# Projecting two tiles ahead of scoring instead of one, in a layered local-attention network on one core

## Chip, cores and metric

One Trainium2 chip, one of its cores. The time is the device time of one execution in microseconds, the median of several runs; less is better. Where durations of single instructions are given, they come from one profiled execution.

## What is computed

Input x is 2048 tokens of 128 channels. First comes a recurrent time mix with two heads and a layer norm; the change doesn't touch it. Then come six layers, and the change is in these:

```python
for i in range(6):                      # DIM 128, HEADS 16, DIM_HEAD 64, WINDOW 32, DIM_INNER 341
    x = attn_layer(shift_tokens(x), Wqkv[i], ...) + x
    x = ffn_layer(shift_tokens(x), ...) + x
...
q, k, v = split(shift_tokens(x) @ Wqkv)             # 3 x 1024 columns
q, k = rotary(l2norm(q) * q_scale), rotary(l2norm(k) * k_scale)
attn = softmax(mask(q @ k.T * 8))       # blocks of 32 tokens see their own and the block before
x = (attn @ v) @ Wo + x
...
a, gate = split(layernorm(shift_tokens(x)) @ W1 + b1)
x = (a * gelu(gate)) @ W2 + b2 + x
```

`shift_tokens` takes half of the channels from the token before. A last layer norm closes the program. All of it is float32.

## The kernel before

The 2048 tokens are 16 tiles of 128, and the six layers make 96 tiles in a row (`STEPS`), numbered through. A step s of the loop works on several tiles at once, one stage for each: p (before: p = s+1) is projected, normed and rotated; a = s is scored; b = s-1 is mixed with its values and goes through the output projection; and once in two steps a pair of older tiles goes through the FFN. `norm` and `down` (the FFN's second half) are in odd steps, `up` (its first half) is in even ones. The variable h counts these pairs.

Each of the five engines runs its own list, written out by hand in the functions `step` under `@block.tensor`, `@block.vector`, `@block.scalar` and `@block.gpsimd`, and in order. They meet at semaphores only: `after(engine, semaphore, count)` and `wait_ge` wait, `then_inc` counts up. `stand_alone` puts an increment in between so that a wait stands alone. The first steps and the last are written out one by one, and the middle is a loop over pairs of steps.

TensorE (PE) has in a step, in this order: the transposes of the probabilities of b; the projection of the queries of p into `bank_a` (tensor `proj_a`) and of the keys into `bank_b` (`proj_b`); the transposes of the rotated queries of a; the mix of b, 64 small products of `p_t` with `v_win`, which count `mixed`; the transposes of the rotated keys; those of `heads_out`; the scores of a; the projection of the values of p, again into `bank_a`; the FFN's second half and the centring (odd steps) or the transposes of the normed tokens (even steps); the output projection; and in even steps the FFN's first half, whose results lie in `bank_b` and in half of `bank_t` (`turn`).

ScalarE (ACT) squares queries and keys, copies transposes out of PSUM, applies gelu and the exponential, and copies the values of p from `bank_a` to `v_tok` (tensor `val`). VectorE (DVE) sums the squares, takes the inverse root in nine small operations, scales to `unit`, divides, takes the maxima and subtracts them. GpSimd (POOL) makes the rotation: `across`, `along` and their sum `rotated`, and the shifted input `shift_a`.

The values need another layout: row groups of 32 tokens, each with the group before it. SP makes it with 16 copies from SBUF to SBUF for each tile, in `spread(m, odd)`. These lines set its place; they are the same before and after:

```python
now, old = v_tok[odd], v_tok[1 - odd]       # two val buffers
sp.wait_ge(v_laid, m + 1)                   # ACT has copied the values of tile m
after(sp, mixed, 2 * (m - 1))               # tile m - 2 has been mixed: its v_win buffer is free
...
act.wait_ge(v_projected, 2 * p + 2)         # ACT, ahead of its copy to v_tok:
after(act, v_spread, 256 * p)               # all copies of tiles 0 to p - 1 have landed
...
pe.wait_ge(v_spread, 256 * b + 256)         # PE, ahead of the mix of b
...
after(pe, v_laid, p)                        # PE, ahead of the queries: bank_a has been copied
```

The weights of the next layer are loaded by SP too, between the spreads, when their last user of the layer before is done.

## Time and profile before

| | us |
|---|---|
| median of 3 runs | 2007.84 (2001.0 to 2007.87) |
| the profiled execution | 2001.63 |
| its span, first to last instruction | 1999.8 |
| TensorE busy | 1771.6 (89%) |
| VectorE busy | 1543.1 (77%) |
| GpSimd busy | 1454.8 (73%) |
| ScalarE busy | 1156.1 (58%) |
| mean granted TensorE clock | 0.975 of full speed |

Busy shares are means over the span. The layers take all but the first 200 us or so and the last 15. Instructions that issue a DMA aren't counted as busy, so SP has no row in this table; its issues show in a timeline only. An engine's idle time is written in brackets behind the instruction that ended it, with the one that it waited for.

### The profile page before, as it was taken

To read this page: it belongs to the slowest core of one execution; us is meant where nothing else is said; L and a number is where in the kernel's file an instruction comes from. 1 tells how busy PE (TensorE), PEld (TensorE's weight loads), DVE (VectorE), ACT (ScalarE), POOL (GpSimd) and SP (SyncE) were. 2 spreads that over 40 slices of the span, in tenths; PEclk is the share of its full clock that TensorE was granted. 3 is DMA by queue.
4 is the path that set the end of the run, shared out by engine and by line. 5 is a ranking of instruction groups with operands and counts; after the bars stand their busy time and mean duration, and the time that the engine had idled before them with its cause. 6 is when DMAs were issued, how large, how long until landed. Compare 5 with 4: busy or idle time off the path is not lost. (4 is left out here: it accounts for less than half of the span.)

```text
span 1999.8 us, 85355 instructions
## 1 busy us (share of the span) xinstructions
PE 1771.6 (89%) x34184; PEld 1277.4 (64%) x34184; DVE 1543.1 (77%) x2729; ACT 1156.1 (58%) x1966; POOL 1454.8 (73%) x967
## 2 busy tenths in 40 slices
PE   7764789999999999999999999999999999999995
PEld 3453466666666666666666666666666666666664
DVE  4774798778878877788788777887887788778864
ACT  2311456666666666666666666666666666666663
POOL 3221787787788778877887787778777877887771
PEclk9985899999999999999999999999999999999998
DMA  4000222223232223222223322233222232322220
GB/s 151 2 3 1 56 63 57 64 60 84 66 74 58 54 55 94 63 68 58 63 56 85 76 67 55 52 81 81 62 58 62 61 86 63 74 60 52 55 63 22
DMA packets 93581, 123.43 MB, mean 62 GB/s; under 512 B 27760, under 2 KB 41808, under 8 KB 93392
## 3 DMA queue, kind: packets, MB, share of 16 engines
q1 hardware_dynamic: 93232, 122.42, 24.3%
q8 instruction: 46, 0.75, 0.2%
q10 hardware_dynamic: 288, 0.13, 0.0%
q14 instruction: 15, 0.12, 0.0%
HBM read 20.74 MB, written 1.05 MB: 11 GB/s over the span
## 5 line engine op out<-in xcount | busy, mean ns | idle before, releaser
L999 POOL TENSOR_TENSOR across<-unit,turns 128x1024 f32<-128x1024 f32 x192 | 497.4, 2591 | 275.5 <-issue 265.6
L1006 POOL TENSOR_TENSOR rotated<-along,across 128x1024 f32<-128x1024 f32 x192 | 495.7, 2582 | 14.2
L1155 DVE TENSOR_REDUCE sums<-squares 128x16 f32<-128x1024 f32 x192 | 234.0, 1219 | 177.9 <-ACT squares L1054 177.7
L1246 PE MATMUL turn<-identity,rotated 128*128 128x128 f32 x1536 | 204.7, 276 | 35.5 <-POOL rotated L1006 34.3
L1246 PEld LDWEIGHTS turn<-identity,rotated 128*128 128x128 f32 x1536 | 172.3, 141 | 98.0 <-issue 82.5
L1032 POOL TENSOR_TENSOR along<-unit,turns 128x1024 f32<-128x1024 f32 x96 | 228.0, 2375 | 0.0
L1350 PE MATMUL proj_a<-w_qkv,shift_a 128*128 128x512 f32 x384 | 189.5, 616 | 36.3 <-DVE unit L1180 30.1
L1114 ACT COPY val<-proj_a 128x1024 f32<-128x1024 f32 x96 | 97.2, 1012 | 180.7 <-PE proj_a L1350 180.7
L1379 PE MATMUL att<-o_t,w_o 128*128 128x128 f32 x1536 | 188.9, 277 | 0.0
L1278 PE MATMUL proj_a<-w_qkv,shift_a 128*128 128x512 f32 x384 | 184.4, 603 | 5.0 <-POOL shift_a L989 3.7
L1379 PEld LDWEIGHTS att<-o_t,w_o 128*128 128x128 f32 x1536 | 181.0, 193 | 1.0 <-issue 1.0
L1089 ACT COPY k_t<-turn 128x512 f32<-128x512 f32 x192 | 103.2, 589 | 134.5 <-PE turn L1246 134.5
L1293 PE MATMUL proj_b<-w_qkv,shift_a 128*128 128x512 f32 x384 | 180.9, 593 | 0.0
L1233 DVE TENSOR_TENSOR along<-unit,turns 128x1024 f32<-128x1024 f32 x96 | 165.7, 1726 | 0.0
L1054 ACT ACTIVATE squares<-proj_a 128x1024 f32<-128x1024 f32 x96 | 98.2, 1023 | 115.8 <-PE proj_a L1278 115.8
L1312 PE MATMUL att<-v_win,p_t 64*32 64x64 f32 x12288 | 154.2, 225 | 0.8 <-ACT p_t L1074 0.8
L1338 PEld LDWEIGHTS turn<-k_t,q_t 64*32 64x32 f32 x12288 | 128.3, 105 | 41.4 <-issue 41.1
L1074 ACT COPY p_t<-att 128x512 f32<-128x512 f32 x192 | 103.1, 589 | 89.0 <-PE att L1246 89.0
L1312 PEld LDWEIGHTS att<-v_win,p_t 64*32 64x32 f32 x12288 | 135.6, 105 | 20.1 <-issue 16.9
L1161 DVE TENSOR_TENSOR heads_out<-att,inv_mass 128x512 f32<-128x512 f32 x192 | 123.6, 686 | 31.4 <-PE att L1312 31.4
L1338 PE MATMUL turn<-k_t,q_t 64*32 64x64 f32 x12288 | 144.2, 225 | 0.0
L1172 DVE TENSOR_TENSOR logits<-turn,row_max 128x512 f32<-128x512 f32 x192 | 132.8, 692 | 6.7
(201 smaller groups left out, 3366.2 us busy)
## 6 DMA issues: line engine op xcount, KB each, us to landing
v_win<-val SPq DMA_DIRECT2D x1536, 64.0 KB, 2.0
w_qkv<-wqkv_dram SPq DMA_DIRECT2D x18, 512.0 KB, 3.9
w_o<-wo_dram SPq DMA_DIRECT2D x6, 512.0 KB, 4.7
where<-positions_dram SPq DMA_DIRECT2D x1, 2048.0 KB, 10.7
w_ffn<-ffn_dram SPq DMA_DIRECT2D x12, 170.5 KB, 2.3
w_ffn<-ffn_dram SPq DMA_DIRECT2D x6, 192.0 KB, 2.3
x_tok<-x_dram SPq DMA_DIRECT2D x4, 256.0 KB, 4.2
out_dram<-final SPq DMA_DIRECT2D x4, 256.0 KB, 2.4
```

The lines of the kernel that those rows point to most:

```text
L999: pool.tensor_tensor(a[:, :, ::-1, :], u, table, ALU.mult).then_inc(acrossed[j], 1)
L1006: pool.tensor_tensor(rotated[j][:, :, :], along[j][:, :, :], across[j][:, :, :], ALU.add).then_inc(rotated_in[j], 1)
L1032: pool.tensor_tensor(along[0][:, :, :], unit[0][:, :, :], turns[mine][:, 0, :].unsqueeze(1).broadcast_to([128, HEADS, HEAD]), ALU.mult).th ...
L1155: dve.tensor_reduce(sums[:, j, :], squares[j][:, :, :], AX.X, ALU.add).then_inc(summed[j], 1)
L1233: dve.tensor_tensor(along[1][:, :, :], unit[1][:, :, :], turns[mine][:, 2, :].unsqueeze(1).broadcast_to([128, HEADS, HEAD]), ALU.mult).the ...
L1246: mm = pe.transpose(bank[:, TILE * (i % 4):TILE * (i % 4) + TILE], buffer[:, TILE * i:TILE * i + TILE], identity[:, :])
L1278: mm = pe.matmul(bank_a[:, half, :], shift_a[mine][:, :], w_qkv[:, 512 * half:512 * half + 512], start=True, stop=True)
L1293: mm = pe.matmul(bank_b[:, half, :], shift_a[mine][:, :], w_qkv[:, base:base + 512], start=True, stop=True)
L1312: mm = pe.matmul(bank_s[WINDOW * w:WINDOW * w + WINDOW, par, HEAD * a_:HEAD * a_ + HEAD], p_t[rows, a_, WINDOW * w:WINDOW * w + WINDOW], v ...
L1338: mm = pe.matmul(bank_t[WINDOW * w:WINDOW * w + WINDOW, par, HEAD * a_:HEAD * a_ + HEAD], q_t[rows, a_, WINDOW * w:WINDOW * w + WINDOW], k ...
L1350: pe.matmul(bank_a[:, par, :].rearrange("p (a e) -> p a e", a=PAIRS), shift_a[mine][:, :], values[:, par, :, :], start=True, stop=True).th ...
L1379: mm = pe.matmul(bank_s[:, 0, 0:TILE], w_o[:, a_, :], o_t[:, a_, :], start=(a_ == 0), stop=(a_ == PAIRS - 1))
```

## The change

Step s now projects tile s+2 while it still scores tile s: p = s+2 on all engines, and the loop begins one step earlier (-2), with one round of two steps less. `rotated` has a pair of buffers for each parity of the tile. The projection of the queries leaves its place after the transposes of the probabilities; it is now that of tile s+3 and stands at the step's end, behind the output projection and ahead of the FFN's first half. ACT's square and DVE's sum of the query's squares go to the front of the next step. POOL's shifted input runs one tile further ahead, and in SP's list the loads of the next layer's weights stand between the spreads of other tiles.

```diff
-        rotated = [sb(f"rotated{i}", [128, HEADS, HEAD]) for i in range(2)]
+        rotated = [[sb(f"rotated{i}_{k}", [128, HEADS, HEAD]) for i in range(2)] for k in range(2)]
...
-        FIRST, ROUNDS = 7, 44
+        FIRST, ROUNDS = 7, 43
...
-            return {"p": 0 <= s + 1 < STEPS, "a": 0 <= s < STEPS, "b": 0 <= s - 1 < STEPS, "next": 0 <= s + 2 < STEPS,
+            return {"p": 0 <= s + 2 < STEPS, "a": 0 <= s < STEPS, "b": 0 <= s - 1 < STEPS, "next": 0 <= s + 3 < STEPS,
...
-            for s in range(-1, FIRST):
+            for s in range(-2, FIRST):
...
                     load_when(load_projection, k_projected, first, layer, 1)
+                    spread(first - 2, 0)
                     load_when(load_projection, v_projected, 2 * first, layer, 2)
                     spread(first - 1, 1)
                     spread(first, 0)
+                    spread(first + 1, 1)
...
-                    after(pool, (q_turned, k_turned)[j], 2 * p)
-                    pool.tensor_tensor(rotated[j][:, :, :], along[j][:, :, :], across[j][:, :, :],
+                    after(pool, (q_turned, k_turned)[j], 2 * (p - 1))
+                    pool.tensor_tensor(rotated[odd][j][:, :, :], along[j][:, :, :], across[j][:, :, :],
...
-                        shift_input(s + 2, odd, h - 4 if odd else h - 3)
+                        shift_input(s + 3, 1 - odd, h - 3)
...
-                    p, a, b, mine = s + 1, s, s - 1, 1 - odd
+                    p, a, b, mine = s + 2, s, s - 1, 1 - odd
...
+                    if live["p"]:
+                        square(0)
                     if live["down"]:
...
-                        square(0)
                         square(1)
...
-                        act.copy(v_tok[mine][:, :, :, :], bank_a[:, :, :].rearrange("p a (h e) -> p a h e", e=HEAD))\
+                        act.copy(v_tok[odd][:, :, :, :], bank_a[:, :, :].rearrange("p a (h e) -> p a h e", e=HEAD))\
...
+                        sum_squares(0)
                     if live["b"]:
...
-                        sum_squares(0)
                         sum_squares(1)
...
+                def project_queries(m, parity):
+                    pe.wait_ge(shifted, 2 * m + 2)
+                    pe.wait_ge(q_in, (layer_of(m) + 1) * 16)
+                    after(pe, v_laid, m)
+                    stand_alone(pe, passed)
+                    for half in range(2):
+                        mm = pe.matmul(bank_a[:, half, :], shift_a[parity][:, :], w_qkv[:, 512 * half:512 * half + 512],
+                                       start=True, stop=True)
+                    mm.then_inc(q_projected, 1)
...
                     if live["p"]:
+                        pe.wait_ge(k_in, (layer_of(p) + 1) * 16)
                         pe.wait_ge(shifted, 2 * p + 2)
-                        pe.wait_ge(q_in, (layer_of(p) + 1) * 16)
-                        after(pe, v_laid, p)
-                        stand_alone(pe, passed)
-                        for half in range(2):
-                            mm = pe.matmul(bank_a[:, half, :], shift_a[mine][:, :], w_qkv[:, 512 * half:512 * half + 512],
-                                           start=True, stop=True)
-                        mm.then_inc(q_projected, 1)
-                    if live["p"]:
-                        pe.wait_ge(k_in, (layer_of(p) + 1) * 16)
                         after(pe, united[1], p)
                         if odd:
...
-                        transposes(bank_t[:, 0, :], rotated_flat[0], 0, q_turned)
+                        transposes(bank_t[:, 0, :], rotated_flat[odd][0], 0, q_turned)
...
                         mm.then_inc(attended, 1)
+                    if live["next"]:
+                        project_queries(s + 3, mine)
                     if live["up"]:
...
+                project_queries(0, 0)
                 run(pe, step)
```

PE, at the end of an even step (s) and the start of the next, odd one; before:

```order
L1379 MATMUL att<-o_t,w_o 128x128 x3
L1262 MATMUL proj_b<-normed,w_ffn 128x256 [waits normed_f]
L1262 MATMUL proj_b<-normed,w_ffn 128x256 x3
L1262 MATMUL turn<-normed,w_ffn 85x256 [waits centred]
L1262 MATMUL turn<-normed,w_ffn 85x256
L1246 MATMUL att<-identity,probs 128x128 [waits weighed,xb_ready]
L1246 MATMUL att<-identity,probs 128x128 x7
L1278 MATMUL proj_a<-w_qkv,shift_a 128x512 [waits v_laid,shifted,q_in]
L1278 MATMUL proj_a<-w_qkv,shift_a 128x512
L1293 MATMUL proj_b<-w_qkv,shift_a 128x512 [waits gated,k_in,k_united]
L1293 MATMUL proj_b<-w_qkv,shift_a 128x512
```

and with the change:

```order
L1386 MATMUL att<-o_t,w_o 128x128 x3
L1266 MATMUL proj_a<-w_qkv,shift_a 128x512 [waits v_laid,shifted,q_in]
L1266 MATMUL proj_a<-w_qkv,shift_a 128x512
L1277 MATMUL proj_b<-normed,w_ffn 128x256 [waits normed_f]
L1277 MATMUL proj_b<-normed,w_ffn 128x256 x3
L1277 MATMUL turn<-normed,w_ffn 85x256 [waits centred]
L1277 MATMUL turn<-normed,w_ffn 85x256
L1251 MATMUL att<-identity,probs 128x128 [waits weighed,xb_ready]
L1251 MATMUL att<-identity,probs 128x128 x7
L1300 MATMUL proj_b<-w_qkv,shift_a 128x512 [waits gated,k_united,k_in,shifted]
L1300 MATMUL proj_b<-w_qkv,shift_a 128x512
```

The query projection (two instructions into `proj_a`) has moved ahead of the FFN's first half, and the keys' projection now follows the transposes of the probabilities directly; it keeps its wait for `gated`.

DVE at the same place, from the input of the FFN to the sums of squares of the next step; before:

```order
L1223 TENSOR_TENSOR xb<-att,xa 128x128 [waits attended]
L1233 TENSOR_TENSOR along<-unit,turns 128x1024 [waits k_rotated,table_made,k_united]
L1187 TENSOR_REDUCE mass<-probs 128x16 [waits mass_inverted,weighed]
L1191 RECIPROCAL inv_mass<-mass 128x16 [waits scaled_out,massed]
L1196 SCALAR_TENSOR_TENSOR hidden<-proj_b,w_ffn,gelu 128x256 [waits gelued] x2
L1196 SCALAR_TENSOR_TENSOR hidden<-turn,w_ffn,gelu 85x256 [waits gelued]
L1155 TENSOR_REDUCE sums<-squares 128x16 [waits rooted,q_squared]
L1155 TENSOR_REDUCE sums<-squares 128x16 [waits rooted,k_squared]
```

and with the change:

```order
L1228 TENSOR_TENSOR xb<-att,xa 128x128 [waits attended]
L1238 TENSOR_TENSOR along<-unit,turns 128x1024 [waits k_rotated,table_made,k_united]
L1159 TENSOR_REDUCE sums<-squares 128x16 [waits rooted,q_squared]
L1193 TENSOR_REDUCE mass<-probs 128x16 [waits mass_inverted,weighed]
L1197 RECIPROCAL inv_mass<-mass 128x16 [waits scaled_out,massed]
L1202 SCALAR_TENSOR_TENSOR hidden<-proj_b,w_ffn,gelu 128x256 [waits gelued] x2
L1202 SCALAR_TENSOR_TENSOR hidden<-turn,w_ffn,gelu 85x256 [waits gelued]
L1159 TENSOR_REDUCE sums<-squares 128x16 [waits rooted,k_squared]
```

The sum for the queries now stands ahead of the mass, its reciprocal and the three products `hidden`.

ACT at the same place, from the copy of the values to the squares; before:

```order
L1114 COPY val<-proj_a 128x1024 [waits v_spread,v_projected]
L1061 ACTIVATE probs<-logits 128x8x64 [waits massed,p_turned,centred]
L1122 ACTIVATE normed<-att,w_ffn 128x256 [waits up_in,norm_turned]
L1061 ACTIVATE probs<-logits 128x8x64 [waits massed,p_turned,centred]
L1068 ACT_TABLE_LOAD [waits widened]
L1068 ACTIVATE gelu<-proj_b,w_ffn 128x256 [waits down_in]
L1068 ACTIVATE gelu<-proj_b,w_ffn 128x256 [waits widened]
L1068 ACTIVATE gelu<-turn,w_ffn 85x256 [waits widened]
L1074 COPY p_t<-att 128x512 [waits mixed,p_turned] x2
L1054 ACTIVATE squares<-proj_a 128x1024 [waits q_summed,q_projected]
L1054 ACTIVATE squares<-proj_b 128x1024 [waits k_summed,k_projected]
```

and with the change:

```order
L1118 COPY val<-proj_a 128x1024 [waits v_spread,v_projected]
L1064 ACTIVATE probs<-logits 128x8x64 [waits massed,p_turned,centred]
L1126 ACTIVATE normed<-att,w_ffn 128x256 [waits up_in,norm_turned]
L1064 ACTIVATE probs<-logits 128x8x64 [waits massed,p_turned,centred]
L1057 ACTIVATE squares<-proj_a 128x1024 [waits q_summed,q_projected]
L1073 ACT_TABLE_LOAD [waits widened]
L1073 ACTIVATE gelu<-proj_b,w_ffn 128x256 [waits down_in]
L1073 ACTIVATE gelu<-proj_b,w_ffn 128x256 [waits widened]
L1073 ACTIVATE gelu<-turn,w_ffn 85x256 [waits widened]
L1079 COPY p_t<-att 128x512 [waits mixed,p_turned] x2
L1057 ACTIVATE squares<-proj_b 128x1024 [waits k_summed,k_projected]
```

The first of the two squares has moved ahead of the gelus; the copy to `val`, with its wait for `v_spread`, stands where it stood, ahead of both exponentials, but it is the copy of tile s+2 now.

## Rows read from the trace of the kernel before

**Rows 1.** Busy time of each engine in two steps: stretch, length, engines, clock, DMA.
```profile
1008.56:1044.99 36.43, 33.91 (x660) 24.71 (x661) 29.32 (x52) 23.11 (x39) 29.23 (x20) 1.00 0.24 58
```

**Rows 2.** PE's waits over the whole program: total us, times, longest.
```profile
PE turn L1246 <- POOL rotated L1006: 34.3, 51, 1.9
PE proj_a L1350 <- DVE unit L1180: 30.1, 90, 0.5
PE att L1246 <- issue: 27.9, 45, 0.6
```

**Rows 3.** PE's timeline over two steps: start, us, engine, line, operation, idle before.
```profile
1008.56 1.06 PE L1246 MATMUL att<-identity,probs 128*128 128x128 f32 x8 [0.62 <-issue]
...
1013.86 1.59 PE L1312 MATMUL att<-v_win,p_t 64*32 64x64 f32 x128
...
1020.28 1.96 PE L1350 MATMUL proj_a<-w_qkv,shift_a 128*128 128x512 f32 x4 [0.23 <-DVE unit L1180]
...
1024.40 1.99 PE L1262 MATMUL proj_b<-normed,w_ffn 128*128 128x256 f32 x8 [0.16 <-ACT normed L1122]
...
1027.10 1.04 PE L1246 MATMUL att<-identity,probs 128*128 128x128 f32 x8
1027.97 1.88 PE L1278 MATMUL proj_a<-w_qkv,shift_a 128*128 128x512 f32 x4
1029.69 1.88 PE L1293 MATMUL proj_b<-w_qkv,shift_a 128*128 128x512 f32 x4
...
1032.37 1.62 PE L1312 MATMUL att<-v_win,p_t 64*32 64x64 f32 x128
...
1038.88 1.96 PE L1350 MATMUL proj_a<-w_qkv,shift_a 128*128 128x512 f32 x4 [0.41 <-DVE unit L1180]
...
1042.42 1.95 PE L1379 MATMUL att<-o_t,w_o 128*128 128x128 f32 x16
1044.99 1.06 PE L1246 MATMUL att<-identity,probs 128*128 128x128 f32 x8 [0.62 <-issue]
```

**Rows 4.** SP's timeline of one spread and the next one's start; DMA landing times.
```profile
1023.60 0.52 SPq L945 DMA_DIRECT2D v_win<-val  x1
...
1033.03 0.59 SPq L948 DMA_DIRECT2D v_win<-val  x1
1042.21 0.51 SPq L945 DMA_DIRECT2D v_win<-val  x1
...
DMA to landing us min/median/max: 1.9/2.0/4.0
```

**Rows 5.** ACT's timeline, the copy to `val` in the even step.
```profile
1022.35 1.01 ACT L1114 COPY val<-proj_a 128x1024 f32<-128x1024 f32 x1 [1.73 <-PE proj_a L1350]
```

**Rows 6.** ACT's timeline, the square of the queries in the odd step.
```profile
1029.97 1.02 ACT L1054 ACTIVATE squares<-proj_a 128x1024 f32<-128x1024 f32 x1 [1.16 <-PE proj_a L1278]
```

**Rows 7.** DVE's timeline in the odd step.
```profile
1026.00 1.21 DVE L1187 TENSOR_REDUCE mass<-probs 128x16 f32<-128x1024 f32 x1
...
1028.25 0.47 DVE L1196 SCALAR_TENSOR_TENSOR hidden<-turn,w_ffn,gelu 85x256 f32<-85x256 f32 x1
1031.13 1.22 DVE L1155 TENSOR_REDUCE sums<-squares 128x16 f32<-128x1024 f32 x1 [2.40 <-ACT squares L1054]
```

**Rows 8.** First part of the program: busy times and clock, then PE's timeline.
```profile
40.00:130.00 90.00, 68.36 (x1380) 42.55 (x1380) 64.60 (x126) 27.20 (x59) 22.60 (x19) 0.92 0.01 2
98.00:101.00 3.00, 3.00 (x20) 1.76 (x19) 1.80 (x3) 0.59 (x1) 0.85 (x1) 1.00 0.00 0
120.00:123.00 3.00, 3.00 (x24) 2.55 (x25) 3.00 (x4) 0.58 (x1) 0.00 (x0) 0.50 0.02 5
...
97.78 0.66 PE L680 MATMUL turn<-identity,x_tok 128*128 128x128 f32 x4 [2.41 <-DVE x_tok L622]
...
119.91 1.11 PE L774 MATMUL turn<-identity,y_g 128*128 128x128 f32 x4 [1.90 <-DVE y_g L571]
...
210.97 3.75 PE L1278 MATMUL proj_a<-w_qkv,shift_a 128*128 128x512 f32 x4 [1.30 <-ACT val L1114]
```

More of the change, by code:

```diff
@@ L955, in _ @@
                 sp.wait_ge(cleared, 2)
-                for m in range(5):
+                for m in range(6):
                     spread(m, m % 2)
-                with sp.Fori(0, 5) as i:
-                    spread(i * 2 + 5, 1)
+                with sp.Fori(0, 4) as i:
                     spread(i * 2 + 6, 0)
+                    spread(i * 2 + 7, 1)
                 with sp.Fori(1, DEPTH) as layer:
@@ L967, in _ @@
                     spread(first, 0)
+                    spread(first + 1, 1)
                     load_when(load_wo, attended, first, layer)
-                    spread(first + 1, 1)
                     spread(first + 2, 0)
+                    spread(first + 3, 1)
                     load_when(load_up, widened, layer * (NC_ * TILES // 2), layer)
-                    spread(first + 3, 1)
                     spread(first + 4, 0)
                     load_when(load_down, xa_ready, layer * (TILES // 2) + XA_BASE, layer)
-                    with sp.Fori(0, 5) as i:
-                        spread(first + i * 2 + 5, 1)
+                    spread(first + 5, 1)
+                    with sp.Fori(0, 4) as i:
                         spread(first + i * 2 + 6, 0)
+                        spread(first + i * 2 + 7, 1)
+                spread(STEPS - 2, 0)
                 spread(STEPS - 1, 1)
@@ L1011, in step @@
                 def step(s, h, odd, live):
-                    p, mine = s + 1, 1 - odd
+                    p = s + 2
                     if live["p"]:
@@ L1016, in step @@
                         after(pool, alonged[0], p - 1)
-                        pool.tensor_tensor(turns[mine][:, :, :], where[:, tile_of(p), :, :], scales[:, layer_of(p), :, :],
+                        pool.tensor_tensor(turns[odd][:, :, :], where[:, tile_of(p), :, :], scales[:, layer_of(p), :, :],
                                            ALU.mult).then_inc(table_made, 1)
@@ L1041, in step @@
                     if live["p"]:
-                        add_turned(1, p)
+                        add_turned(1, p, odd)
                 run(pool, step)
@@ L1149, in step @@
                 def step(s, h, odd, live):
-                    p, a, b, mine = s + 1, s, s - 1, 1 - odd
+                    p, a, b, mine = s + 2, s, s - 1, 1 - odd
                     def sum_squares(j):
@@ L1233, in step @@
                         dve.tensor_tensor(along[1][:, :, :], unit[1][:, :, :],
[L1234 removed]
+                                          turns[odd][:, 2, :].unsqueeze(1).broadcast_to([128, HEADS, HEAD]),
                                           ALU.mult).then_inc(alonged[1], 1)
@@ L1248, in transposes @@
                     mm.then_inc(signal, 1)
-                rotated_flat = [r[:, :, :].rearrange("p h e -> p (h e)") for r in rotated]
+                rotated_flat = [[r[:, :, :].rearrange("p h e -> p (h e)") for r in pair] for pair in rotated]
                 probs_flat = probs[:, :, :, :].rearrange("p a b c -> p (a b c)")
@@ L1292, in step @@
                             base = INNER + 512 * half
-                            mm = pe.matmul(bank_b[:, half, :], shift_a[mine][:, :], w_qkv[:, base:base + 512],
+                            mm = pe.matmul(bank_b[:, half, :], shift_a[odd][:, :], w_qkv[:, base:base + 512],
                                            start=True, stop=True)
@@ L1299, in step @@
                         stand_alone(pe, passed)
-                        transposes(bank_t[:, 0, :], rotated_flat[0], 0, q_turned)
+                        transposes(bank_t[:, 0, :], rotated_flat[odd][0], 0, q_turned)
                         if live["down"]:
                             pe.wait_ge(gated, NC_ * (h + 1))
-                        transposes(bank_t[:, 1, :], rotated_flat[0], 1, q_turned)
+                        transposes(bank_t[:, 1, :], rotated_flat[odd][0], 1, q_turned)
                     if live["b"]:
@@ L1320, in step @@
                             pe.wait_ge(q_laid, 2 * a + j + 1)
-                            transposes(bank_t[:, j, :], rotated_flat[1], j, k_turned)
+                            transposes(bank_t[:, j, :], rotated_flat[odd][1], j, k_turned)
                     if live["b"]:
@@ L1349, in step @@
                         for par in range(2):
-                            pe.matmul(bank_a[:, par, :].rearrange("p (a e) -> p a e", a=PAIRS), shift_a[mine][:, :],
+                            pe.matmul(bank_a[:, par, :].rearrange("p (a e) -> p a e", a=PAIRS), shift_a[odd][:, :],
                                       values[:, par, :, :], start=True, stop=True).then_inc(v_projected, 1)
```

14 lines of the change are left out of this document (7 added, 7 removed).

## Prediction

> **What bounds the kernel now.** I began with the busy times of one stretch of two steps in the middle of the layers (from one transpose of the probabilities to the same one two steps on). The stretch lasts 36.43 us and PE is busy for 33.91 of it at full clock, while DVE, POOL and ACT have 7 to 13 us to spare [rows 1]. So TensorE sets the pace, with 2.5 us of idle time per two steps. PE's waits say where those are: before the transposes of `rotated` (34.3 us in 51 cases), before V's projection (30.1 in 90), and before the transposes of the probabilities (27.9 in 45) [rows 2]. The whole idle time that a deeper pipeline could remove is some 60 to 90 us of 1999.8.
>
> Next I read PE's timeline over the two steps [rows 3] for the order and price of its blocks, and then the queue that the page's busy shares don't count: SP's. For each tile SP issues 16 copies from `val` into the two `v_win` buffers. The first of one tile starts at 1023.60, the last at 1033.03, and each lands 2.0 us after its issue starts [rows 4]. One spread of V therefore takes 9.43 + 2.0 = 11.43 us, two thirds of a step, and it begins 0.24 us after ACT's copy to `val` ends (1022.35 + 1.01) [rows 5]. Its result is wanted one step later, so today nobody waits for it.
>
> **What the change does to that queue.** `spread(m)` waits for `mixed` of tile m-2, because there are two `v_win` buffers, and ACT's copy of tile p to `val` waits for the spread of tile p-1, because there are two `val` buffers. Neither line is changed, but p is now s+2, while `mixed` in step s still belongs to tile s-1. Today the spread of tile s waits for a mix that ended a step before. Afterwards the copy of tile s+2, late in step s, needs the spread of tile s+1 complete, and that spread can't begin before the mix of tile s-1, in the middle of the same step. What hid the 11.43 us, a step of other work, is gone. A ring closes: mix (PE), 16 issues (SP), landing, copy to `val` (ACT), query projection (PE, it needs the bank that the copy frees), and on to the next mix.
>
> Behind the waiting copy on ACT stand both exponentials, the layer norm's work and the next square, so the next step's first transposes can't run ahead of it. Behind the query projection on PE stands all of the next step.
>
> **The period of the ring.** From the end of a mix to the start of the query projection: 0.24 us until SP's first issue (taken from the wait for `v_laid`, the nearest row), 9.43 + 2.0 until all has landed, 0.05 to wake ACT, 1.01 for the copy, 0.07 to wake PE: 12.80 us. The two small ones are estimates, between nothing and the 0.14 us that DVE takes to follow ACT (1029.97 + 1.02 to 1031.13 [rows 6, 7]).
>
> From the query projection to the end of the next mix, from an odd step into an even one: transposes of the probabilities, keys' projection, transposes of the queries and the mix, 1008.56 to 1013.86 + 1.59, is 6.89 us with the query projection inside [rows 3]. The order changes, the sum doesn't. Interval: 6.89 + 12.80 = 19.69 us.
>
> From an even step into an odd one there is a second new wait. The keys' projection waits for all three `gated` products, because `proj_b` holds the FFN's output. Today the query projection stands between the FFN's first half and it; now only 0.87 us of transposes do (1027.10 to 1027.97 [rows 3]). DVE moreover now sums the query's squares first, ahead of the mass and the three products. From the start of the query projection: 3.02 until its square has ended (1027.97 to 1029.97 + 1.02 [rows 3, 6]), 0.14 to wake DVE, 1.22 for the sum, 2.72 from the start of the mass to the end of the third product (1026.00 to 1028.25 + 0.47), 0.06 back to PE, an estimate like the two above: 7.16 us [rows 7]. PE itself would be there after 1.72 + 2.70 + 0.87 = 5.29 [rows 3], so it waits 1.9 us. From the keys' projection to the mix's end are 4.30 us (1029.69 to 1032.37 + 1.62) [rows 3]. Interval: 7.16 + 4.30 + 12.80 = 24.26 us.
>
> Two steps take 43.95 us instead of 36.43, which is 7.52 more. The ring holds from step 1, the first with a mix, to step 93, the last with a projection: 92 intervals, 46 pairs, 346 us.
>
> What the change gives back is worth nothing in this ring: the wait for `rotated` and the one before the probabilities lie in time in which PE now waits longer for something else. Even without the ring the first wouldn't pay: after the mix DVE must divide, take nine root operations and scale before V's projection may start (1032.37 + 1.62 to 1038.88, 4.89 us), and in the odd step, where nobody waits for `rotated`, that wait is only longer (0.41 against 0.23) [rows 3]. The second spare buffers, the table's other parity and the fill by one more step cost nothing that I can see: POOL has its 7 us per pair, and the step added at the start is one less at the end. SP's five loads per layer wait for events (the last query or key projection of the layer before, its last output projection) that come at the end of a step or ahead of its mix, so the next spread, which waits for the mix, isn't held up by them.
>
> **The clock.** PE now stands idle before each query projection. After the mix it has work until V's projection, the output projection and the FFN's second half are done: 8.8 us in an even step (1013.86 + 1.59 to 0.16 before 1024.40), 10.4 in an odd one (1032.37 + 1.62 to 1042.42 + 1.95) [rows 3]. The idle times are 12.80 less these: 4.0 and 2.4 us, and 1.9 before the keys. In the layers today the granted clock is 1.00. In the first part of the program, with waits of this size, it is 0.92 over 40 to 130 us, that is 14 us at half speed (1.2 GHz), which I read as four falls of 3.3 to 3.6 us each. After the 1.90 us wait before 119.91 it fell (0.50 from 120 to 123), after the 2.41 us before 97.78 it didn't (1.00 from 98 to 101) [rows 8]. At half speed the query projection takes 3.75 us (at 210.97) instead of 1.88 [rows 3, 8]. I take a fall as nearly certain at 4.0 us, at four in ten for 2.4, at two in ten for 1.9: 1.5 falls in two steps, each costing half of 3.3 us, 2.5 us. What resumes after each idle time is on the ring, so this adds in full: 46 x 2.5 = 115 us.
>
> By the Trainium skill ("TensorE: Matmul & The Clock Gate", the section on HAM oscillation) a matmul loop whose recurring waits are long enough meets a cold array in every round, not in some. [...] The trace agrees in kind, with falls after waits of this size, but shows that not each such wait brings one.
>
> **Sum.** The profiled execution took 2001.63 us (span 1999.8). 2001.6 + 346 + 115 = 2463. The median of the runs shown is 2007.8, 6 us above it, so a few us more are possible; for one or two intervals at the ends that are shorter I stay with 2460.
>
> By the Trainium skill ("DMA: Bandwidth & Descriptors", Rules for kernel authors) a DMA should be issued early and its semaphore waited for late. The change moves the issue behind a later event and leaves the wait where it was, which speaks against it; the landing time here, 2.0 us, is the size that page gives for a DMA's fixed part. The sum uses the row.
>
> **Rivals.**
> - A, the ring without the clock: the falls don't come, or where PE waits anyway. 2001.6 + 346 = 2348, with 2300 to 2390 for my rounding of four small wake-ups (0.1 us in each interval is 9 us). For it: a 2.4 us wait left the clock up. Against: the 4.0 us. Chance 0.2.
> - B, three falls in every pair: 5.0 us, 2001.6 + 346 + 230 = 2578, up to 2610 where a fall lasts longer after a long idle time. Chance 0.12.
> - C, the ring doesn't bind, because SP gets its spread done elsewhere in the step. Then only the wait before the keys (1.9) and the removed one before the probabilities (0.62 [rows 3]) remain, 46 x 1.3 = 60: 2062. It would need the 11.43 us to shrink below what PE does between the mix and the end of V's projection, 4.89 + 1.79 = 6.7 us (V's projection runs from 1038.88 to the next block; 1.79 is an estimate from the 1.72 of the query's), that is 0.3 us an issue where the trace has 9.43 / 15 = 0.63. Chance 0.04.
> - D, faster: the deeper pipeline gives back the waits for `rotated` and before the probabilities, 34.3 + 27.9 = 62 us, 1939. One mechanism: more distance between projecting and scoring. It decides only if the spread is complete when V's projection ends, the same 6.7 us, and if DVE is early enough with the products. Chance 0.03.
>
> **How the numbers follow.** The forecast's own case (one to two falls a pair) has 0.6 and spans 2400 to 2530. With A and part of B the range is 2335 to 2560. The rest, 0.01, is no change. A measurement of this kernel tells a change from none at about 0.5%, 10 us. Slower holds A, B, C and the forecast: 0.96; faster 0.03, same 0.01.
>
> **What would show it.** In the changed kernel's profile: ACT's wait before the copy to `val` is ended by the landing of `v_win` and totals several hundred us; SP's first issue of each spread follows the mix, not the copy; PE's idle time stands before the query projection (2 to 4 us) and before the keys' projection in every second step (near 1.9), and none before `rotated`; PE's busy share drops to some 75 to 80%; and the granted clock in the layers falls below 1.00, to some 0.90. Two steps take about 46.4 us, the intervals alternately near 20.5 and 26. Wrong would be: issues that start right after the copy, a PE still 90% busy, or landing times other than 2 us because the copies now meet other traffic.

## The result, and the profile after

The changed kernel takes 2484.09 us (median of 4 runs, 2482.08 to 2486.11). The kernel before, run beside it on the same chip, takes 2005.72 us (4 runs, 2001.0 to 2007.87). The ratio is 1.239, with a 95% interval of 1.236 to 1.242: 478 us slower. The prediction was 2460 us, with a range of 2335 to 2560.

The page of the changed kernel, its busy times and the granted clock in 40 slices:

```profile
span 2480.3 us, 85593 instructions
PE 1934.7 (78%) x34184; PEld 1355.2 (55%) x34184; DVE 1496.6 (60%) x2729; ACT 1141.6 (46%) x1966; POOL 1444.0 (58%) x965
PEclk9877888899999999999999999999999999999998
```

TensorE is busy for 78% of the span. The 40 digits of the clock are nearly all 9, as they are for the kernel before, so they can't tell the two apart; the stretches below can. The second view is the list of waits: engine, line, what ended the wait, total us, times, longest.

```profile
ACT val L1118 <- DMA v_win<-val: 605.4, 93, 8.4
PE proj_a L1266 <- issue: 291.4, 86, 5.0
```

Two further answers of the same view, more of PE's waits and SP's own:

```profile
PE proj_a L1266 <- ACT val L1118: 36.0, 9, 6.2
PE proj_b L1300 <- DVE hidden L1202: 64.8, 45, 1.8
```

```profile
SPq L75 <- PE att L1319: 867.9, 94, 13.5
```

PE's 34.3 us before the transposes of `rotated` [rows 2] are gone. In their place stand 327 us before the query projection (291.4 + 36.0) and 65 us before the keys' projection. ACT waits 93 times for the landing of `v_win` before it copies V, and SP waits 94 times for the mix before it begins a spread. "issue" at L1266 is a wait that the profile could not name. It is the wait for ACT's copy, as the timelines show. PE over two steps:

```profile
1206.87 2.58 PE L1266 MATMUL proj_a<-w_qkv,shift_a 128*128 128x512 f32 x4 [2.58 <-issue]
...
1213.90 1.49 PE L1319 MATMUL att<-v_win,p_t 64*32 64x64 f32 x128
...
1228.04 3.26 PE L1266 MATMUL proj_a<-w_qkv,shift_a 128*128 128x512 f32 x4 [4.07 <-issue]
...
1236.57 1.96 PE L1300 MATMUL proj_b<-w_qkv,shift_a 128*128 128x512 f32 x4 [1.42 <-DVE hidden L1202]
...
1239.33 1.49 PE L1319 MATMUL att<-v_win,p_t 64*32 64x64 f32 x128
...
1253.49 1.95 PE L1266 MATMUL proj_a<-w_qkv,shift_a 128*128 128x512 f32 x4 [2.59 <-issue]
```

And SP's queue and ACT's copy between the first mix and the second query projection:

```profile
1215.51 0.51 SPq L945 DMA_DIRECT2D v_win<-val  x1
...
1224.93 0.59 SPq L948 DMA_DIRECT2D v_win<-val  x1
```

```profile
1226.93 1.01 ACT L1118 COPY val<-proj_a 128x1024 f32<-128x1024 f32 x1 [6.36 <-DMA v_win<-val]
```

Read these as one loop. The mix ends at 1215.39 (1213.90 + 1.49), and SP's first issue follows 0.12 us later. The last of 16 issues starts 9.42 us after the first, and ACT's copy starts 2.00 us later, when it has landed. The query projection starts 1.11 us after the copy's start. From mix to query projection are 12.65 us, where 12.80 was predicted. The intervals between query projections are 21.17 and 25.45 us in this pair, together 46.62, where the prediction had about 20.5, 26 and 46.4, and where the kernel before needs 36.43 [rows 1]. The mean of forty pairs (517.12 to 2359.33 us) is 46.06.

Stretches of the changed kernel: length, busy us of PE, its weight loads, DVE, ACT and POOL, then clock, DMA share and GB/s.

```profile
1206.87:1253.47 46.60, 37.83 (x660) 26.77 (x661) 28.36 (x51) 22.76 (x40) 29.03 (x20) 0.93 0.19 45
1224.00:1228.00 4.00, 0.00 (x0) 0.00 (x0) 1.56 (x2) 1.07 (x2) 3.92 (x3) 1.00 0.27 66
1228.00:1232.00 4.00, 3.96 (x7) 2.02 (x8) 0.00 (x0) 2.03 (x4) 3.87 (x2) 0.57 0.00 0
1232.00:1236.00 4.00, 3.15 (x19) 2.46 (x17) 3.38 (x6) 3.87 (x7) 2.79 (x6) 1.00 0.00 0
240.00:2440.00 2200.00, 1760.96 (x31564) 1246.69 (x31564) 1341.82 (x2407) 1074.38 (x1842) 1366.17 (x892) 0.93 0.21 51
```

PE stands idle for 4 us up to 1228, then works at nearly half speed for most of 4 us, then at full speed again. Over the layers the mean clock is 0.93, where the kernel before has 1.00 [rows 1]; this is 300 us at half speed. The wait before the keys (1.42 us) brings no fall here. The pair shown has a fall at both query projections, but only half of the pairs have. In the pair from 1116.63 the projections behind the shorter wait run at full speed, and the clock of the pair is higher:

```profile
1116.63 1.96 PE L1266 MATMUL proj_a<-w_qkv,shift_a 128*128 128x512 f32 x4 [2.56 <-issue]
...
1136.13 3.51 PE L1266 MATMUL proj_a<-w_qkv,shift_a 128*128 128x512 f32 x4 [4.07 <-issue]
...
1161.82 1.96 PE L1266 MATMUL proj_a<-w_qkv,shift_a 128*128 128x512 f32 x4 [2.56 <-issue]
```

```profile
1116.63:1161.82 45.19, 36.18 (x660) 25.57 (x661) 28.21 (x51) 22.69 (x40) 29.04 (x20) 0.96 0.19 46
```

In the forty pairs from 517.12 us on, the clock falls at all 40 projections behind the wait of 4.1 us, at 20 of the 40 behind the wait of 2.6 us, and nowhere else: 1.5 falls a pair.

### The profile page after: what moved, and what is told of

Read it like the earlier page. It is cut to its first block and busy times, and to the rows that moved or that the text cites. A ratio compares the mean times of both kernels' runs of the same rounds, so it can differ in the third digit from the quotient of the medians.

```text
span 2480.3 us, 85593 instructions
## 1 busy us (share of the span) xinstructions
PE 1934.7 (78%) x34184; PEld 1355.2 (55%) x34184; DVE 1496.6 (60%) x2729; ACT 1141.6 (46%) x1966; POOL 1444.0 (58%) x965
## 5 line engine op out<-in xcount | busy, mean ns | idle before, releaser
L1002 POOL TENSOR_TENSOR across<-unit,turns 128x1024 f32<-128x1024 f32 x192 | 451.8, 2353 | 722.4 <-issue 712.2
L1266 PE MATMUL proj_a<-w_qkv,shift_a 128*128 128x512 f32 x384 | 284.4, 882 | 331.1 <-issue 291.4
L1266 PEld LDWEIGHTS proj_a<-w_qkv,shift_a 128*128 128x128 f32 x384 | 87.8, 252 | 423.0 <-issue 423.0
L1300 PE MATMUL proj_b<-w_qkv,shift_a 128*128 128x512 f32 x384 | 189.2, 615 | 64.8 <-DVE hidden L1202 64.8
L1357 PE MATMUL proj_a<-w_qkv,shift_a 128*128 128x512 f32 x384 | 192.3, 624 | 20.6 <-issue 15.3
L1057 ACT ACTIVATE squares<-proj_b 128x1024 f32<-128x1024 f32 x96 | 98.5, 1026 | 161.0 <-PE proj_b L1300 161.0
L1345 PEld LDWEIGHTS turn<-k_t,q_t 64*32 64x32 f32 x12288 | 144.7, 105 | 50.0 <-issue 41.1
L1345 PE MATMUL turn<-k_t,q_t 64*32 64x64 f32 x12288 | 169.3, 225 | 0.3 <-issue 0.3
L1319 PE MATMUL att<-v_win,p_t 64*32 64x64 f32 x12288 | 143.6, 226 | 1.7 <-issue 0.9
L1300 PEld LDWEIGHTS proj_b<-w_qkv,shift_a 128*128 128x128 f32 x384 | 69.5, 202 | 125.1 <-issue 125.1
L1319 PEld LDWEIGHTS att<-v_win,p_t 64*32 64x32 f32 x12288 | 127.6, 105 | 18.5 <-issue 18.3
```

Source lines behind the costliest of these rows:

```text
L1002: pool.tensor_tensor(a[:, :, ::-1, :], u, table, ALU.mult).then_inc(acrossed[j], 1)
L1057: act.activation(squares[j][:, :, :], by_head((bank_a, bank_b)[j]), ACT.Square)\
L1266: mm = pe.matmul(bank_a[:, half, :], shift_a[parity][:, :], w_qkv[:, 512 * half:512 * half + 512], start=True, stop=True)
L1300: mm = pe.matmul(bank_b[:, half, :], shift_a[odd][:, :], w_qkv[:, base:base + 512], start=True, stop=True)
L1319: mm = pe.matmul(bank_s[WINDOW * w:WINDOW * w + WINDOW, par, HEAD * a_:HEAD * a_ + HEAD], p_t[rows, a_, WINDOW * w:WINDOW * w + WINDOW], v ...
L1345: mm = pe.matmul(bank_t[WINDOW * w:WINDOW * w + WINDOW, par, HEAD * a_:HEAD * a_ + HEAD], q_t[rows, a_, WINDOW * w:WINDOW * w + WINDOW], k ...
```

## The experiments

Each kernel was timed beside the kernel before on the same chip. Ratios are to that kernel, with 95% intervals. The median of before lay between 2004 and 2008 us.

**1. Take the ring away: four `val` buffers.** ACT's copy of tile p then waits for the spread of tile p-2, begun a step earlier. SP also waits, before each spread, for the landing of the one before it. Against the changed kernel:

```diff
-        v_tok = [sb(f"val{i}", [128, 2, PAIRS, HEAD]) for i in range(2)]
+        v_tok = sb("val", [128, 4, 2, PAIRS * HEAD])
...
-                    now, old = v_tok[odd], v_tok[1 - odd]
+                    now, old = m % 4, (m + 3) % 4
...
+                    after(sp, v_spread, 256 * m)
+                    stand_alone(sp, passed)
...
-                        after(act, v_spread, 256 * p)
-                        act.copy(v_tok[odd][:, :, :, :], bank_a[:, :, :].rearrange("p a (h e) -> p a h e", e=HEAD))\
+                        after(act, v_spread, 256 * (p - 1))
+                        act.copy(v_tok[:, bass.ds(p % 4, 1), :, :].rearrange("p one b x -> p (one b) x"), bank_a[:, :, :])\
```

> The changed kernel with four buffers for the values (val) instead of two; ACT's copy of tile p then waits for the spread of tile p-2, not p-1, and SP starts a spread only when the one before it has landed, so that the counts stay unambiguous. Everything else of the change stays. Ring theory: the ring mix, spread, copy, query projection is open, and only the keys' wait for the gated products remains of the loss: 2062 us (2040 to 2095), PE's wait before the query projection near zero, clock in the layers back at 1.00. Rival, the order of the step costs it (the query projection at the end and the sum ahead of the mass on DVE hold PE, ACT and DVE up whatever the buffers): the time stays above 2400 us.

Measured: 2050.19 us, ratio 1.022 (1.019 to 1.026), as expected. The ring with all that it drags along is worth 2484 - 2050 = 434 us. PE's waits for the copy before the query projection fall from 327 us to 3.9. What is left is the second new wait, before the keys' projection (first row), at full clock (second view, the layers):

```profile
PE proj_b L1302 <- DVE hidden L1204: 81.2, 45, 1.8
```

```profile
240.00:1990.00 1750.00, 1581.99 (x31112) 1158.64 (x31113) 1401.25 (x2390) 1062.62 (x1820) 1371.42 (x888) 1.00 0.26 64
```

The 45 waits of 1.8 us are the 1.9 us that the prediction worked out, and the whole is near its rival C (2062).

**2. Keep the ring, change the number of issues.** The same bytes in 20 pieces, then in 10. For twenty, the own rows of blocks 2 and 3 go in two pieces of 16 rows; for ten, one copy of 64 rows serves each of the blocks 1 to 3. The counts that ACT and PE wait for are adapted:

```diff
-                            sp.dma_start(v_win[odd][own_rows, w, :],
-                                         flat[0][WINDOW * w:WINDOW * w + WINDOW, :]).then_inc(v_spread, 16)
+                            pieces = 2 if w > 1 else 1
+                            for i in range(pieces):
+                                rows_ = WINDOW // pieces
+                                sp.dma_start(v_win[odd][base + WINDOW + rows_ * i:base + WINDOW + rows_ * (i + 1), w, :],
+                                             flat[0][WINDOW * w + rows_ * i:WINDOW * w + rows_ * (i + 1), :])\
+                                    .then_inc(v_spread, 16)
```

```diff
-                        for w in range(BLOCKS):
-                            sp.dma_start(v_win[odd][own_rows, w, :],
-                                         flat[0][WINDOW * w:WINDOW * w + WINDOW, :]).then_inc(v_spread, 16)
-                            before = flat[0][WINDOW * (w - 1):WINDOW * w, :] if w else flat[1][TILE - WINDOW:TILE, :]
-                            sp.dma_start(v_win[odd][base:base + WINDOW, w, :], before).then_inc(v_spread, 16)
+                        sp.dma_start(v_win[odd][own_rows, 0, :], flat[0][0:WINDOW, :]).then_inc(v_spread, 16)
+                        sp.dma_start(v_win[odd][base:base + WINDOW, 0, :],
+                                     flat[1][TILE - WINDOW:TILE, :]).then_inc(v_spread, 16)
+                        for w in range(1, BLOCKS):
+                            sp.dma_start(v_win[odd][base:base + 2 * WINDOW, w, :],
+                                         flat[0][WINDOW * (w - 1):WINDOW * (w + 1), :]).then_inc(v_spread, 16)
```

> The changed kernel with 20 copies for each spread: four of the 32-row copies are split into two of 16 rows. Ring theory: 4 x 0.63 = 2.53 us more in each of 92 intervals, 2484 + 233 = 2717 us, up to 2760 where the longer idle times lower the clock more often. If the spread is not on the path: 2484 us.

> The changed kernel with 10 copies for each spread instead of 16: for the blocks 1 to 3 one copy of 64 rows does what two of 32 did (same bytes). Ring theory with a cost per issue: the spread shrinks by 6 x 0.63 = 3.8 us, the ring from 12.8 to 9.0 us behind the mix, and PE's own work (8.8 and 10.4 us) becomes about as long: 2070 us (2050 to 2130). If an issue costs by its rows, the spread stays at 11.4 us and so does the time, 2484 us. If the order of the step is to blame and not the spread: also 2484 us.

Measured: 2791.89 us with twenty (ratio 1.392, 1.387 to 1.398) and 2078.1 with ten (1.036, 1.032 to 1.040). Ten came out as expected, twenty 32 us above the upper end of what was expected. Four more issues cost 308 us, 3.35 in each of 92 intervals: 4 x 0.63 = 2.5 are issuing. The rest is put down to the clock, which is 0.88 in the layers (240 to 2740 us) and was 0.93 with sixteen. By its group (busy us, mean ns of one, idle before) the query projection's four products now take 356.2 / 96 = 3.71 us, the half-speed price of [rows 8], every time; in the changed kernel the group has 284.4 us, or 2.96:

```profile
L1270 PE MATMUL proj_a<-w_qkv,shift_a 128*128 128x512 f32 x384 | 356.2, 1083 | 563.7 <-issue 509.0 <-ACT val L1122 51.1 <-POOL shift_a L996 3.7
```

```profile
L1266 PE MATMUL proj_a<-w_qkv,shift_a 128*128 128x512 f32 x384 | 284.4, 882 | 331.1 <-issue 291.4 <-ACT val L1118 36.0 <-POOL shift_a L992 3.7
```

With ten the ring is about as short as PE's own work, and only 16.0 us of waits for the copy are left. The number of issues on SP sets the time, not the bytes.

**3. Keep the ring, keep the clock up.** Idle products with unused results fill PE's wait for the copy. They add to the computation and take nothing from it:

```diff
+                        if live["p"] and live["next"]:
+                            for _ in range(8 if odd else 14):
+                                pe.matmul((bank_s[:, 1] if odd else bank_b[:, 0])[:, 0:TILE], centre[:, :], averager[:, :],
+                                          start=True, stop=True)
```

> The changed kernel with idle work for PE: 8 (odd steps) or 14 (even steps) products of two constant 128x128 tiles ahead of the query projection, into a PSUM bank that nobody reads at that time, 1.95 and 3.4 us of the 2.6 and 4.1 us in which PE waits there. Clock theory: the granted clock in the layers goes to 0.98 or more and each query projection runs at full speed; the changed kernel has about 300 us of half-speed time in the layers, of which at most half is lost: 2340 to 2370 us. If the falls lie where PE waits anyway, and cost nothing: 2484 us.

Measured: 2373.42 us, ratio 1.183 (1.179 to 1.188), 3 us above the expected range. The clock costs 2484 - 2373 = 111 us. Stretch of the layers, and PE's timeline:

```profile
240.00:2340.00 2100.00, 1865.95 (x33512) 1416.70 (x33495) 1338.01 (x2406) 1074.21 (x1844) 1366.42 (x891) 0.99 0.22 54
```

```profile
1206.03 1.96 PE L1266 MATMUL proj_a<-w_qkv,shift_a 128*128 128x512 f32 x4 [0.80 <-issue]
...
1225.53 1.96 PE L1266 MATMUL proj_a<-w_qkv,shift_a 128*128 128x512 f32 x4 [0.97 <-issue]
...
1232.76 1.96 PE L1300 MATMUL proj_b<-w_qkv,shift_a 128*128 128x512 f32 x4 [1.81 <-DVE hidden L1202]
...
1249.69 1.96 PE L1266 MATMUL proj_a<-w_qkv,shift_a 128*128 128x512 f32 x4 [0.81 <-issue]
```

The intervals are 19.50 and 24.16 us, where the ring without the clock was worked out as 19.69 and 24.26. The mean of forty pairs (506.78 to 2254.39 us) is 43.69 us, and the changed kernel's was 46.06: 2.37 us for 1.5 falls. Yet the whole is 2373, not 2348. The copies say where the rest is (count, min/median/max ns, first and last start), of this kernel, then of the kernel before:

```profile
L1118 ACT COPY val<-proj_a x96: 1013/1013/1015, 212.4 to 2299.0; 128x1024 f32<-128x1024 f32 x96
```

```profile
L1114 ACT COPY val<-proj_a x96: 1012/1012/1015, 209.7 to 1934.6; 128x1024 f32<-128x1024 f32 x96
```

From the first copy to the last are 2086.6 us against 1724.9, 361.7 more where 346 was predicted. Ahead of the first lie 2.7 us more, behind the last 7.7 us more (2371.9 - 2299.0 against 1999.8 - 1934.6). Most of what is missing within the ring stands early in the program. These two copies are five intervals apart, 126.04 us, where three of 19.50 and two of 24.16 would be 106.8:

```profile
311.81 1.01 ACT L1118 COPY val<-proj_a 128x1024 f32<-128x1024 f32 x1 [7.09 <-DMA v_win<-val]
...
437.85 1.01 ACT L1118 COPY val<-proj_a 128x1024 f32<-128x1024 f32 x1 [6.81 <-DMA v_win<-val]
```

In each of these intervals two of SP's issues are long, 1.1 to 2.0 us instead of 0.59, and PE, whose wait is then longer than the filling, falls to half speed in some (3.75 us at 363.30). The last section says what stands beside these issues. SP's timeline in one of the spreads, and PE after it:

```profile
352.40 1.77 SPq L948 DMA_DIRECT2D v_win<-val  x1
...
356.74 1.92 SPq L945 DMA_DIRECT2D v_win<-val  x1
```

```profile
363.30 3.75 PE L1266 MATMUL proj_a<-w_qkv,shift_a 128*128 128x512 f32 x4 [3.54 <-ACT val L1118]
```

**4. The keys' wait: DVE's order.** Experiment 1 with the sum of the query's squares back behind the three products:

```diff
-                    if live["p"]:
-                        sum_squares(0)
...
+                        sum_squares(0)
                         sum_squares(1)
```

> The version with four val buffers (2050 us), with DVE's sum for the queries back behind the three gated products. Theory that the rest of the loss is the keys' wait for the products, and that this wait (1.81 us in each odd step) is DVE's order: the products then follow ACT's gelus, 6.2 us after the query projection's start instead of 7.1, and the wait shrinks to 0.9: 2050 - 47 x 0.85 = 2010 us. Rival, the wait is set by ACT alone (the square and the table load ahead of the gelus): the wait stays at 1.8 and the time at 2050.

Measured: 2008.29 us, ratio 1.001 (0.999 to 1.003), as expected.

```profile
PE proj_b L1301 <- DVE hidden L1202: 40.8, 45, 0.9
```

The wait halves, and 42 us go. So 434 + 42 us of the 478 are two waits, taken away one after the other.

**5. Is the depth worth anything?** Experiment 4, with the query projection and its square back in their old places. This is the depth alone:

```diff
+                        project_queries(p, odd)
...
-                    if live["next"]:
-                        project_queries(s + 3, mine)
```

> Depth alone: four val buffers, tile s+2 projected in step s and rotated in two buffers, but the query projection in its old place after the transposes of the probabilities, and the square and the sum where they were in the kernel before. My step says that the wait for the rotated keys (0.58 us in each even step) was hidden behind DVE's chain from the mix to V's projection: same time as the kernel before, 2005 us (1995 to 2015), with the waits for heads_out and before V's projection grown by what the other one loses. Rival, the wait was on the path: 34 us less, 1970.

Measured: 1991.17 us, ratio 0.992 (0.990 to 0.995), between the two expectations. PE's waits:

```profile
PE att L1251 <- DVE heads_out L1166: 33.6, 95, 1.4
PE att L1251 <- issue: 27.7, 45, 0.6
PE proj_a L1358 <- DVE unit L1185: 23.1, 82, 1.3
...
PE proj_b L1277 <- ACT normed L1127: 14.2, 45, 0.7
```

Control, four `val` buffers in the kernel before (the edit of experiment 1 on that kernel):

> The kernel before with four val buffers and nothing else of the change, a control for the runs with four buffers: nothing waits for a val buffer in it, so 2005 us (1998 to 2012). If the 15 us that depth with four buffers gained come from the buffers and not from the depth: 1991 us.

Measured: 2009.86 us, ratio 1.002 (1.001 to 1.004). The buffers alone give nothing, so the 15 us are the depth's.

**6. Is the place worth anything?** The kernel before, with the query projection put behind the FFN's first half at the end of the step, and ACT's square of the queries between the gelus and the copies to `p_t`:

```diff
+                    if live["next"]:
+                        project_queries(s + 2, odd)
```

> Place alone, in the kernel before (one tile ahead, two val buffers): the projection of the queries of tile s+2 is the last thing of step s, behind the FFN's first half instead of ahead of it; the square stands between the gelus and the copies of p_t, the sums as before. It fills the 0.62 us in which PE waits for the output projection to be added in odd steps, and keeps the FFN's products covered: 29 us less. But the transposes of the rotated keys come 0.6 us earlier and POOL doesn't, so that wait grows from 0.58 to 1.2 us and 0.4 of it shows before V's projection: 1985 to 1995 us. If POOL's rotation isn't near the path: 1976.

Measured: 1996.08 us, ratio 0.994 (0.992 to 0.996), 1 us above the expected range. Its waits:

```profile
PE turn L1247 <- POOL rotated L1006: 65.3, 52, 2.1
```

The 27.9 us before the probabilities [rows 2] are gone, and all of it comes back as a wait for `rotated` of 65.3 instead of 34.3. The one for `unit` falls from 30.1 to 18.0, and that is about what the whole gains.

**7. Both, without the two waits.** Four buffers, two tiles ahead, the query projection last, DVE's sum behind the products, ACT's square behind the FFN's activations:

```diff
-                    if live["p"]:
-                        square(0)
                     if live["down"]:
...
                                            bias=w_ffn[0:size, F_B1G + i:F_B1G + i + 1]).then_inc(gelued, 1)
+                    if live["p"]:
+                        square(0)
...
+                        sum_squares(0)
                         sum_squares(1)
...
                         widen(2)
+                    if live["next"]:
+                        project_queries(s + 3, mine)
```

> Both halves without the ring: four val buffers, tile s+2 projected in step s, and the query projection of tile s+3 as the last thing of the step, behind the FFN's first half; the square behind the gelus, the sum behind the products. No ring, no wait of the keys (2.6 us of cover for 1.1 us of gelu and product), no wait for the rotated keys, and 0.62 us filled in each odd step: 2005 - 29 = 1976 us (1965 to 1985), faster than both kernels. If the order at the step's end is not what the rest of the loss comes from: 2050 us.

Measured: 1984.1 us, ratio 0.988 (0.986 to 0.991), at the slow end of the expected range. It beats both kernels. PE now waits for DVE before V's projection in most steps, in the middle of the layers 0.9 us (1141.32) and 0.25 us (1123.93) in turn:

```profile
PE proj_a L1358 <- DVE unit L1186: 42.1, 78, 2.4
PE att L1252 <- DVE heads_out L1167: 34.4, 95, 1.4
```

The same kernel with ten copies a tile:

> The fastest version so far (four val buffers, two tiles ahead, query projection last in the step; 1984 us) with 10 copies for each spread. In that version ACT's copy of the values waits up to 1.8 us for a landing, with 6.3 us of spread instead of 10.1 that wait goes; PE's next wait is DVE's chain to V's projection, which doesn't depend on the copies: 1984 us, or down to 1975 if the copy's wait delays the exponentials. If the 64 small scoring products run slower beside the copies (169 us in all in the changed kernel, 144 in the one before), less time beside them gives part of 15 us: 1970 to 1978.

Measured: 1984.68 us, ratio 0.989 (0.987 to 0.992). Where the spread is hidden, its length is worth nothing; the gain to 1970 or 1978 that the expectation also named didn't come.

**8. Control: twenty issues in the kernel before.**

> The kernel before with 20 copies for each spread instead of 16 (four of the 32-row copies split in two): 2.53 us more for each spread, which the changed kernel paid with 3.3 us for each interval. Here the spread starts when the values are copied and is wanted a step later (18.2 us): the slack of some 4 us hides it, 2005 us (1995 to 2015). If the spread is on the path in this kernel too: 2005 + 94 x 2.5 = 2240 us.

Measured: 2009.04 us, ratio 1.001 (1.000 to 1.003). The four issues that cost 308 us in the changed kernel cost nothing in this one.

## Why the prediction was right, step by step

- **The ring binds.** Shown: cutting one buffer wait removes it (experiment 1), the number of issues moves the time (2), and the same edit is free before the change (8). The 12.80 us were 12.65: SP wakes up 0.12 us sooner than assumed.
- **The two intervals.** Without the clock they were 19.50 and 24.16 us, against 19.69 and 24.26. This term was 0.3 us a pair too high, 13 us in all. What the sum left out is larger: 19 us in five early intervals with SP's long issues, some 10 more in the intervals before those (361.7 - 346 + 13 - 19), where the kernel before is faster than its 36.43 a pair, and 10 at the two ends. So the sum without the clock was 2348 where 2373 was measured. The fill by one more step doesn't come free: the last copy stands one step earlier in the work, and more of the program lies behind it.
- **The keys' wait.** 1.9 us worked out, 1.81 measured at full clock. In the changed kernel the mean is 1.44 (64.8 / 45), since PE itself arrives later when it was at half speed.
- **The clock.** 115 us predicted, 111 measured, and by the predicted parts: 1.5 falls a pair, and 2.37 / 1.5 = 1.58 us of the ring for each, where half of 3.3 was put in. The wait of 4.0 us (4.07) brought a fall each time. The one of 2.4 us (2.56 to 2.6) brought it in 20 of 40 cases, where the prediction gave four in ten, and the keys' wait brought none, where it gave two in ten. An interval behind the shorter wait takes 21.21 us with a fall and 19.52 without. Behind the longer wait the mean is 25.69 us, against 24.17 in the kernel of experiment 3; the keys' wait in it has shrunk. The chances were read from two waits in another part of the program, so that their sum came out at 1.5 is partly luck. The rule of the Trainium skill ("TensorE: Matmul & The Clock Gate", HAM oscillation), that a loop whose recurring waits are long enough meets a cold array in each round, held here for the 4.07 us wait alone. The 2.6 us wait, shorter than those of the page's example, met one in half of the rounds, and rival B's 2578 didn't come.
- **The removed waits "worth nothing".** True in this ring. Wrong in the step that said that even without the ring the first wouldn't pay: the depth alone gives 15 us of the 34. The prediction took DVE's chain between the mix and V's projection as what holds PE in any case. PE's waits in experiment 5 say otherwise: those for `rotated` (34.3), `unit` (30.1) and `heads_out` (24.9) came to 89 us before and come to 57 now, while the one for `normed` rose from 7.7 to 14.2. In the middle of the layers a pair takes 35.97 us (V's projection at 1101.53 and 1137.50) instead of 36.48 (at 1020.28 and 1056.76), and the mix's end to V's projection 4.66 us (1115.24 to 1119.90) instead of 4.89. Why the rest of the 34 us isn't gained is only argued: the scores' products take 14 us longer in that kernel and the mix's 11 us less (below).
- **Rival D** (faster by more distance between projecting and scoring) had a mechanism that exists but was much too large. With the ring away, DVE's order kept and the query projection last in the step, depth and place together give 1984, not 1939.

Taken away in this order, of the 478 us 434 are the ring (111 of them clock), 42 DVE's order, and the remaining 2 are what the projection's place ahead of the FFN costs (17 us, 2008 against 1991) less what the depth gives back (15 us).

## What to carry to other kernels

When a pipeline is made deeper, go through each pair of buffers that the moved stage fills and ask which event frees it, and how long the way from that event is. Here the way led through a queue of 16 issues of 0.63 us that no busy share shows. It was free as long as it had a step to itself, and it cost 434 us without that step, for want of two more buffers (whether one would do was not tried, nor were more `v_win` buffers). A stage that is moved also takes its cover away from what stood behind it: list the waits of its old neighbour, and give DVE and ACT the order in which PE now wants its results.

## What the runs showed of the hardware

- An issue on SP of a copy to `v_win` costs the same for 32 and for 64 rows. With ten copies a tile, those of 64 rows (second row) take 0.597 us in the median, those of 32 rows 0.592. The rows give count, min/median/max ns, first and last start:

```profile
L945 SPq DMA_DIRECT2D v_win<-val x192: 582/592/2009, 217.4 to 2015.0; - x192
...
L948 SPq DMA_DIRECT2D v_win<-val x576: 497/597/1367, 218.0 to 2017.0; - x192
```

- Some issues of the spreads take 0.9 to 2.0 us: 19 of 1536 in the changed kernel, 15 among the first 150 and 4 among the last 31, and 12 in the kernel before, 11 among the first 146 and one among the last three. Each of the 19 starts within 0.6 us of a transfer on queue 8, which the profile calls `instruction`. That queue has 23 transfers (0.38 MB) from 215 to 450 us, 8 from 2370 to 2440, and none from 460 to 2370, where no issue is long. So these long issues go with the loading of code. It is a coincidence in time, not tried by itself.
- The 64 small products of the scores and of the mix don't always take the same time. Groups of the kernel with four buffers and the old place (scores, then mix: total us, mean ns):

```profile
L1346 PE MATMUL turn<-k_t,q_t 64*32 64x64 f32 x12288 | 158.6, 225 | 0.2 <-issue 0.2
L1320 PE MATMUL att<-v_win,p_t 64*32 64x64 f32 x12288 | 142.9, 225 | 0.8 <-ACT p_t L1079 0.8
```

  In the kernel before they take 144.2 and 154.2 us, in the changed one 169.3 and 143.6. The slower ones are in each kernel those that have the copies to `v_win` beside them: the mix before, the scores after. It is a coincidence in time, not tried by itself.
- DVE is slower beside POOL. In the kernel of experiment 7, one of DVE's root operations takes 0.65 us beside POOL's making of its table (1137.43 to 1138.16), and 0.19 us without it. Of its 96 runs the 45 that overlap the table take 0.65 or 0.66 us, and the other 51 at most 0.31 us. This adds to DVE's chain ahead of V's projection, where PE then waits 0.91 us (1141.32).

```profile
1120.70 0.19 DVE L90 SCALAR_TENSOR_TENSOR inv_norm<-sums_min,magic 128x32 int32<-128x32 int32 x1
...
1137.56 0.65 DVE L90 SCALAR_TENSOR_TENSOR inv_norm<-sums_min,magic 128x32 int32<-128x32 int32 x1
```
